# Retrieval shares on 128 partitions, held gathers, late expert weights, and half of the query masks inside the loop

### Which function is being tuned?

```python
# retrieval: 4 banks, 16 heads of 16, softmax over the banks as weights
sigma_q = elu_plus_one(q)
a_unnorm = einsum('bhsd,nhde->nbhse', sigma_q, memories)
norm = einsum('bhsd,nhd->nbhs', sigma_q, memory_norms)
a = a_unnorm / clip(norm, 1e-6, None)[..., None]
a = a * (memory_norms.sum(axis=(1, 2)) >= 1e-6)[:, None, None, None, None]
combined = einsum('nbhse,hn->bhse', a, softmax(bank_weights, axis=-1))
x = x + combined @ Wo.T
# paged attention: 8 query heads, 4 groups of keys, window of 128, queries normed and rotated
q, k = rope(rms(q)), rope(rms(k))
k_blocks = k_blocks.at[blk, :, off, :].set(k)          # new rows go over the cached ones
scores = where(allowed, einsum('bghtd,bgsd->bghts', q, k_all) * SCALE, -inf)
o = einsum('bghts,bgsd->bghtd', softmax(scores), v_all)
```

### What does the change do?

The two halves of the shares stand on the two halves of the 128 partitions, so clip, reciprocal, scaling and split are done once for both; the constants are doubled for it. The quarter of `sig4` that stays on its own partitions is copied by ScalarE, and 24 DMAs in another order copy the rest. The first set of gathers stops after five until these 24 have landed. The DMA of the experts' weights waits for the end of the second set of gathers. In the paged head only the first half of the queries is turned and masked ahead of the loop, by ScalarE alone; the second half is turned behind the first scores and masked by VectorE and ScalarE in the iterations 1 and 2. Some buffers move. Left out of the diff: the constants on the host, and `nb` from 64 to 128 rows.

```diff
+            nb = slice(0, P)
             bw, own = const("bw_all")[nb], const("bw_own")[nb]
@@ -1078,9 +1079,11 @@
         expo = cut(work, 1024, 1024).rearrange("p (r t) -> p r t", r=2)
-        rnorm = work[0:NBANK * NH, 10240:11264]
+
+        rnorm = cut(work, 10240, HALF)
         sel_r = split_buf("select", wmid_at, 0, 1024).rearrange("p (i o) -> p i o", i=NH // 2)
-        rnorms = split_buf("shares_split", work_at, 2048, 2048).rearrange("p (s t) -> p s t", s=2)
+        rnorms = split_buf("shares_split", work_at, 2048, 2 * HALF).rearrange("p (s t) -> p s t", s=2)
+        SHARE = [slice(n * NBANK * NH, (n + 1) * NBANK * NH) for n in range(2)]
         LIN = [(c, n) for c in range(KC) for n in range(2)]
@@ -1096,9 +1099,9 @@
                 for c in range(KC):
-                    mm = nc.tensor.matmul(ps[0:NBANK * NH, n, :], nrc[:, c, :], sig[:, c, n * HALF:(n + 1) * HALF],
+                    mm = nc.tensor.matmul(ps[SHARE[n], 0, :], nrc[:, c, :], sig[:, c, n * HALF:(n + 1) * HALF],
                                           start=(c == 0), stop=(c == KC - 1))
-                mm.then_inc(sem("lin_norm"), 1)
+            mm.then_inc(sem("lin_norm"), 1)
@@ -1109,13 +1112,12 @@
             pe.wait_ge(sem("sel_ready"), 1)
+            pe.wait_ge(sem("lin_share"), 1)
             for u, (i, n) in enumerate(PAIRS):
-                pe.wait_ge(sem("lin_share"), n + 1)
                 if u >= 4:
...
                 for part in range(2):
-                    mm = nc.tensor.matmul(ps[:, 4 + u % 4, :], sel_r[0:NBANK * NH, i, :],
-                                          rnorms[0:NBANK * NH, part, n * HALF:(n + 1) * HALF],
+                    mm = nc.tensor.matmul(ps[:, 4 + u % 4, :], sel_r[SHARE[n], i, :], rnorms[SHARE[n], part, :],
                                           start=(part == 0), stop=(part == 1))
@@ -1155,21 +1157,20 @@
             sigma(3)
-            for n in range(2):
-                h = slice(n * HALF, (n + 1) * HALF)
-                dve.wait_ge(sem("lin_norm"), n + 1)
-                nc.vector.tensor_scalar(rnorm[:, h], ps[nb, n, :], 1e-6, None, ALU.max).then_inc(sem("lin_inv"), 1)
-                dve.wait_ge(sem("lin_inv"), 2 * n + 1)
-                nc.vector.reciprocal(rnorm[:, h], rnorm[:, h]).then_inc(sem("lin_inv"), 1)
-                dve.wait_ge(sem("lin_inv"), 2 * n + 2)
-                dve.wait_ge(sem("lin_coef"), 5)
-                nc.vector.tensor_scalar(rnorm[:, h], rnorm[:, h], coef[nb], None, ALU.mult).then_inc(sem("lin_scale"), 1)
-                dve.wait_ge(sem("lin_hi"), n + 1)
-                nc.vector.tensor_tensor(rnorms[nb, 1, h], rnorm[:, h], rnorms[nb, 0, h].bitcast(F32), ALU.subtract)\
-                    .then_inc(sem("lin_share"), 1)
+            dve.wait_ge(sem("lin_norm"), 1)
+            nc.vector.tensor_scalar(rnorm, ps[:, 0, :], 1e-6, None, ALU.max).then_inc(sem("lin_inv"), 1)
+            dve.wait_ge(sem("lin_inv"), 1)
+            nc.vector.reciprocal(rnorm, rnorm).then_inc(sem("lin_inv"), 1)
+            dve.wait_ge(sem("lin_inv"), 2)
+            dve.wait_ge(sem("lin_coef"), 5)
+            nc.vector.tensor_scalar(rnorm, rnorm, coef, None, ALU.mult).then_inc(sem("lin_scale"), 1)
+            dve.wait_ge(sem("lin_hi"), 1)
+            nc.vector.tensor_tensor(rnorms[:, 1, :], rnorm, rnorms[:, 0, :].bitcast(F32), ALU.subtract)\
+                .then_inc(sem("lin_share"), 1)
             for u, (i, n) in enumerate(PAIRS):
                 dve.wait_ge(sem("lin_spread"), u + 1)
-                dve.wait_ge(sem(f"lin_rep{i // 4}"), 16 * 16)
+                dve.wait_ge(sem(f"lin_rep{i // 4}"), 16 * 12)
+                dve.wait_ge(sem("lin_own"), 4 * (i // 4) + 4)
                 if u >= 8:
@@ -1189,10 +1190,14 @@
                 nc.scalar.activation(expo[:, u % 2, :], neg[:, u % 2, :], ACT.Exp).then_inc(sem("lin_exp"), 1)
-            for n in range(2):
-                h = slice(n * HALF, (n + 1) * HALF)
-                act.wait_ge(sem("lin_scale"), n + 1)
-                nc.scalar.activation(rnorms[nb, 0, h], rnorm[:, h], ACT.Copy).then_inc(sem("lin_hi"), 1)
+
+            for c in range(KC):
+                act.wait_ge(sem("lin_sig"), 2 * c + 2)
+                for r in range(4):
+                    q = slice(32 * r, 32 * r + 32)
+                    nc.scalar.activation(sig4[q, 4 * c + r, :], sig[q, c, :], ACT.Copy).then_inc(sem("lin_own"), 1)
+            act.wait_ge(sem("lin_scale"), 1)
+            nc.scalar.activation(rnorms[:, 0, :], rnorm, ACT.Copy).then_inc(sem("lin_hi"), 1)
             for u, (c, n) in enumerate(BATCH):
@@ -1208,10 +1213,10 @@
         qtok = cut(wmid, 3072, 2048).rearrange("p (g f) -> p g f", g=NT)
-        raw_q = cut(work, 0, 2048).rearrange("p (g k f) -> p g k f", g=NT, k=8)
-        sqr_q = cut(work, 2048, 2048).rearrange("p (g k f) -> p g k f", g=NT, k=8)
-        turns_q = cut(work, 4096, 2048).rearrange("p (m g k f) -> p m g k f", m=4, g=4, k=8)
-        turns_k = cut(work, 6144, 1024).rearrange("p (m g k f) -> p m g k f", m=4, g=4, k=GRP)
+        raw_q = cut(work, 4096, 2048).rearrange("p (g k f) -> p g k f", g=NT, k=8)
+        sqr_q = cut(work, 6144, 2048).rearrange("p (g k f) -> p g k f", g=NT, k=8)
+        turns_q = cut(wbig, 0, 2048).rearrange("p (m g k f) -> p m g k f", m=4, g=4, k=8)
+        turns_k = cut(wmid, 2048, 1024).rearrange("p (m g k f) -> p m g k f", m=4, g=4, k=GRP)
         tables = cut(wmid, 5120, 1024).rearrange("p (u m g f) -> p u m g f", u=2, m=4, g=NT)
@@ -1291,17 +1296,15 @@
                         mm.then_inc(sem("page_proj"), 1)
-            for n in range(2):
+
+            def queries(n):
                 pe.wait_ge(sem("page_rot"), n + 3)
...
                     for g in range(4 * n, 4 * n + 4):
-                        tr = nc.tensor.transpose(ps[:, 2 * hh + n, (g % 4) * P:(g % 4 + 1) * P],
+                        tr = nc.tensor.transpose(ps[:, 6 * n + hh, (g % 4) * P:(g % 4 + 1) * P],
                                                  qtok[:, g, hh * P:(hh + 1) * P], ident)
                     tr.then_inc(sem("page_qt"), 1)
-            pe.wait_ge(sem("page_qm"), 16)
-            pe.wait_ge(sem("page_table"), 10 + B // 4)
-            pe.wait_ge(sem("page_token"), 1)
@@ -1315,6 +1318,8 @@
                     pe.wait_ge(sem("page_exp"), 2 * b - 2)
+                if b == B // 2:
+                    pe.wait_ge(sem("page_qm"), 16)
                 j = slice(32 * (b % 4), 32 * (b % 4) + 32)
@@ -1335,6 +1340,8 @@
                     pe.wait_ge(sem("page_lT"), q4)
+                else:
+                    pe.wait_ge(sem("page_qm"), 16)
                 for a in range(2):
@@ -1361,8 +1368,13 @@
+            queries(0)
+            pe.wait_ge(sem("page_qm"), 8)
+            pe.wait_ge(sem("page_table"), 10 + B // 4)
+            pe.wait_ge(sem("page_token"), 1)
             keys(0)
             scores(0)
+            queries(1)
             for b in range(B + 2):
@@ -1392,12 +1404,10 @@
                     rotate(dve, name, n)
-            for n in range(2):
-                dve.wait_ge(sem("page_qt"), 2 * n + 1)
-                for g in range(GRP):
-                    nc.vector.tensor_scalar(qmask[:, 16 * n:16 * n + 16, g, 0, :],
-                                            ps[:, n, :].rearrange("p (b t) -> p b t", t=S),
-                                            const("quad16")[:, g:g + 1], None, ALU.mult).then_inc(sem("page_qm"), 1)
+            def late_masks(g):
+                dve.wait_ge(sem("page_qt"), 3)
+                nc.vector.tensor_scalar(qmask[:, B // 2:B, g, 0, :], ps[:, 6, :].rearrange("p (b t) -> p b t", t=S),
+                                        const("quad16")[:, g:g + 1], None, ALU.mult).then_inc(sem("page_qm"), 1)
@@ -1425,6 +1435,9 @@
                     before(b)
+                if b in (1, 2):
+                    for g in (2 * b - 2, 2 * b - 1):
+                        late_masks(g)
                 if 1 <= b <= B:
@@ -1460,15 +1473,18 @@
                 copies("q", n, Q_AT, 0)
-            for n in range(2):
-                root("q", n)
-            act.wait_ge(sem("page_rot"), 4)
-            for n in range(2):
-                act.wait_ge(sem("page_qt"), 2 * n + 2)
+            def mask(n, hh, g):
+                act.wait_ge(sem("page_qt"), 2 * n + hh + 1)
+                nc.scalar.activation(qmask[:, B // 2 * n:B // 2 * (n + 1), g, hh, :],
+                                     ps[:, 6 * n + hh, :].rearrange("p (b t) -> p b t", t=S), ACT.Copy,
+                                     scale=const("quad16")[:, g:g + 1]).then_inc(sem("page_qm"), 1)
+
+            root("q", 0)
+            for hh in range(2):
                 for g in range(GRP):
-                    nc.scalar.activation(qmask[:, 16 * n:16 * n + 16, g, 1, :],
-                                         ps[:, 2 + n, :].rearrange("p (b t) -> p b t", t=S), ACT.Copy,
-                                         scale=const("quad16")[:, g:g + 1]).then_inc(sem("page_qm"), 1)
```

(33 more changed lines are left out.)

### What did one profiled run look like?

The page is one execution under the profiler, slowest core; times in us unless marked ns, Lnnn a source line. Parts: engine busy times, 40 slices in busy tenths (PEclk is TensorE's granted clock), DMA queues, the critical chain, the costliest instruction groups (busy, mean ns, idle before and its releaser), DMA issues.

```text
span 654.3 us, 10498 instructions
## 1 busy us (share of the span) xinstructions
PE 510.2 (78%) x4069; PEld 371.8 (57%) x4069; DVE 368.5 (56%) x784; ACT 235.7 (36%) x510; POOL 282.4 (43%) x263
## 2 busy tenths in 40 slices
PE   3976899999998999996965359476998873377675
PEld 1545558886876888665423126354766662366665
DVE  2645568885986776476364137944568354123231
ACT  6124863343433433355410013453455231033230
POOL 4034535553442322456277700577540107466660
PEclk9977699999998999996885559767999886599897
DMA  4980071000000000100079529110000002772326
GB/s 152 420 363 2 3 214 38 1 1 1 0 1 0 2 0 2 49 2 3 7 184 240 143 76 371 53 35 22 14 16 2 2 1 97 254 246 83 109 85 193
DMA packets 25376, 56.99 MB, mean 87 GB/s; under 512 B 4829, under 2 KB 17298, under 8 KB 24432
## 3 DMA queue, kind: packets, MB, share of 16 engines
q1 hardware_dynamic: 17776, 39.16, 17.7%
q0 software_dynamic: 7552, 17.16, 9.1%
HBM read 45.28 MB, written 12.37 MB: 88 GB/s over the span
## 4 chain that ended last, share of the span: by engine, by line
PE 28%; issue 7%; DVE 6%; another core or an unknown queue 4%; DMA 3%; POOL 3%; ACT 1%; SPq 0%; POOLq 0%; DVEq 0%; ACTq 0%
PE ps L1322 4%; PE ps L1708 2%; PE ps L1117 2%; DMA work<-sorted 2%; PE ps L1319 2%; PE ps L1734 1%; PE ps L403 1%; POOL sorted L1790 1%; PE ps L1332 1%; POOL chosen L1803 1%; DVE work L1270 1%; PE ps L1381 1%; PE ps L1127 1%; PE ps L691 1%
## 5 line engine op out<-in xcount | busy, mean ns | idle before, releaser
L691 PE MATMUL ps<-x_split,gate_up_split 128*128 128x512 f32 x408 | 102.8, 395 | 0.0
L691 PEld LDWEIGHTS ps<-x_split,gate_up_split 128*128 128x128 f32 x408 | 76.9, 189 | 18.9 <-issue 2.2
L884 POOL TENSOR_TENSOR gate_up_split<-wbig,gate_up_split 128x768 fp32r<-128x768 f32 (+1 forms) x25 | 43.9, 1758 | 73.1 <-ACT gate_up_split L824 73.1
L1924 POOL DMA_INDIRECT work<-new_kv,prepi x40 | 43.1, 1078 | 49.5 <-DMA new_kv<-work 38.3
L715 PE MATMUL ps<-hidden_split,down_split 128*128 128x512 f32 x168 | 46.4, 406 | 7.5 <-ACT hidden_split L873 6.0
L890 POOL TENSOR_TENSOR down_split<-wbig,down_split 128x384 fp32r<-128x384 f32 (+1 forms) x25 | 29.4, 1174 | 50.4 <-ACT down_split L831 50.3
L1924 POOL DMA_INDIRECT work<-in_cache_dram,prepi x40 | 38.5, 963 | 20.1 <-issue 11.9
L806 DVE TENSOR_TENSOR hidden_split<-work,hidden_split 128x512 fp32r<-128x512 f32 x34 | 29.9, 881 | 23.1 <-ACT hidden_split L873 23.1
L873 ACT ACTIVATE hidden_split<-work 128x512 fp32r<-128x512 f32 x34 | 21.4, 631 | 56.6 <-DVE work L801 56.6
L715 PEld LDWEIGHTS ps<-hidden_split,down_split 128*128 128x128 f32 x168 | 32.3, 194 | 15.9 <-issue 8.8
L1803 POOL DMA_INDIRECT chosen<-work x31 | 30.9, 997 | 22.6 <-ACT work L1779 12.1
(11 more groups left out here) (312 smaller groups left out, 1202.9 us busy)
## 6 DMA issues: line engine op xcount, KB each, us to landing
wbig<-in_wE_dram SPq DMA_DIRECT2D x1, 6528.0 KB, 19.2
wbig<-in_wF_dram SPq DMA_DIRECT2D x1, 4992.0 KB, 21.1
wbig<-work SPq DMA_DIRECT2D x32, 128.0 KB
sorted<-wmid SPq DMA_DIRECT2D x1, 3999.0 KB, 15.4
wbig<-in_wG_dram SPq DMA_DIRECT2D x1, 3072.0 KB, 28.0
work<-chosen SPq DMA_DIRECT2D x8, 256.0 KB, 5.1
work<-sorted SPq DMA_DIRECT2D x1, 1935.0 KB
small<-in_small_dram SPq DMA_DIRECT2D x1, 1614.0 KB, 7.2
```

The costliest lines, as they stand in the source:

```text
L691: mm = nc.tensor.matmul(o, gus[:, w % 2, a, 2 * m + k, :], xs[:, b, k, n * HALF:(n + 1) * HALF], start=(k == 0 and a == b), stop=(k == KC ...
L884: nc.gpsimd.tensor_tensor(gus[:, k % 2, 1, 0:self.gu_chunks], self.gate_up[:, :, j * P:(j + 1) * P], gus[:, k % 2, 0, 0:self.gu_chunks].bi ...
L1924: return nc.gpsimd.indirect_dma_start(dst, None, table, bass.IndirectOffsetOnAxis(ap=rows.bitcast(U32), axis=0), **({} if bound is None el ...
```

### How long did it take before?

| | |
|---|---|
| median of 3 runs | 658.6 us (657.28 to 660.65) |
| the profiled execution, its own time | 656.54 us |
| its span in the trace | 654.3 us |
| PE busy | 510.2 us (78%) |
| PE weight loads busy | 371.8 us (57%) |
| DVE busy | 368.5 us (56%) |
| POOL busy | 282.4 us (43%) |
| ACT busy | 235.7 us (36%) |
| mean granted clock of TensorE | 0.87 |

### Faster or slower?

Run time went up by 0.73%.

The changed kernel took 664.01 us (median of 33 runs, 658.84 to 670.04), the kernel before in the same rounds 659.19 us (654.94 to 665.85): a ratio of 1.0073, 95% interval 1.0052 to 1.0095. It became slower by 0.7%. The profiled execution has a span of 663.9 us.

A forecast was written before the change was run, and what follows sets the result against it. The prediction took waits, not work, to bound the kernel where the change acts. First keys 23 us earlier, less 3.6 us added to the loop, gave about 19 us saved: 639 us, 629 to 653 in 8 of 10 cases.

The forecast's parts named there:

- 24 replica DMAs instead of 32, with the gathers held, land by 350, 15 us earlier: Retrieval: dropping 8 replica DMAs and the gathers' traffic, at 0.7 us an issue, lands the sigma replicas at 350, not 365.4.
- One pass of clip and reciprocal for both halves, shares ready near 345.6: Retrieval, VectorE: shares pass once instead of twice, saving one reciprocal of 3.35 us; the one share is ready at about 345.6.
- Sixteen pairs and four memory products in some 22 us: Retrieval, after the replicas land: this work takes some 22 us at the low clock.
- The retrieval ends about 22 us earlier, if the unnamed wait goes too: End of the retrieval: about 22 us earlier, provided VectorE's wait of some 12 us until 381.9 also goes.
- the likeliest case: Whole kernel: 639 us, with the retrieval about 22 us shorter; faster by over 0.5% was given 0.87.
- strongest way to the other side: Retrieval: release hangs on the gathers' end, so it stands until 401, 19 us later; kernel about 673 us; slower side 0.08.
- The gathers bound the second set, first keys near 405: Paged head: 35 gathers run until about 396, second set moves up 17 us, first keys near 405 instead of 428.3.
- Late masks and turns of the queries put 3.6 us into the loop: Paged loop: late masks add about 2.6 us and late transposes about 1 us.
- Late expert weights cost nothing: Experts' weights: they land near 490 and are not needed by then in full, so no cost was counted.

### Why was the prediction wrong?

**The main cause.** The change stops the indirect gathers of cached rows after five of 40 until the replicas of the sigmas have landed: a hold. Once GpSimd has issued a gather every 1.25 us for a while, the counts that TensorE adds to a semaphore behind a finished matmul reach ScalarE and VectorE late, by up to 27 us, and the waits for them end only 3 to 8 us after the last gather. The hold moved that last gather from 374.4 to 392.9 us. By 374.4 us the retrieval had only half of its last projection left; then it waited 22.2 us for a count, and it ended at 402.8 us instead of 398.0. With the hold taken out the kernel took 657.7 us (ratio 0.9984 to the kernel before), with the hold alone put into the kernel before 670.6 us (ratio 1.0110). The whole change took 664.0 us, a ratio of 1.0073. Why gathers delay the counts is not shown.

**24 replica DMAs instead of 32, with the gathers held, land by 350, 15 us earlier.** Right: the gathers that wait for them restarted at 350.3. The issues began at 332.6 and not 331.6, and took 0.63 us each and not 0.7. (At 0.7 us, 24 issues from 331.6 on end at 348.4, not 348.6.)

**One pass of clip and reciprocal for both halves, shares ready near 345.6.** Right: VectorE's last step of it ran from 344.0 to 344.7.

**Sixteen pairs and four memory products in some 22 us.** Nearly right: they ran from 344.9 to 368.5, 23.7 us, with a granted clock of 0.50 from 350 to 363 us.

**The retrieval ends about 22 us earlier, if the unnamed wait goes too.** This is the step that failed: the retrieval ended 4.8 us later. The amount of work was sized well: with the gathers moved behind the retrieval x was complete at 374.7, and with a gather only every 2.55 us at 372.8, against 398.0 before. But the likeliest case assumed that a wait of some 12 us which the profile could not name would go, and gave no reason. It did not go: the 22.2 us of TensorE stood in its place. The rows did show that it ended 7.5 us after the last gather was issued, and the prediction's strongest way to the other side was built on just that, with a chance of 0.08, which was far too low. A wait that bounds the stage and has no name is not a gap to be subtracted.

**That way's own sum: the release hangs on the end of the gathers, the kernel takes 673 us.** Its mechanism was right and its size too large by 9 us. It let the whole retrieval stand until 401, 19 us late, and took about 5 us off for the shorter head. The release came at 395.9, 3.1 us behind the last issue at 392.9, and by then TensorE had half of the projection done, so x was complete only 4.8 us later than before. The 4.7 us that the head won came back in the loop, as told below.

**The gathers bound the second set, first keys near 405.** Wrong in the changed kernel: the second set began at 418.6 and not near 396, since it puts in new keys that are computed from x, and it waited for these; the first keys came at 428.4. This step rested on the failed one.

**Late masks and turns of the queries put 3.6 us into the loop.** About right as far as it can be read: with the head put back as before the loop was 4.5 us shorter and the head 4.7 us longer, and the time was the same, 663.5 us. Part of the 4.5 us can be the granted clock of the loop, 0.75 with the late masks and 0.84 without.

**Late expert weights cost nothing.** They landed at about 508 us, not near 490, since all behind the retrieval was later than forecast; the first instruction on them came at 515.7. Nothing speaks against the step: the kernel without the hold had them late as well and equals the kernel before. They were not tried alone.

### What carries over to other kernels?

When every engine of a stage stands idle and the profile names no releaser, look at what had been finished long before, and which engine is busy with something unrelated: compare the end of the product with the start of its reader, and the end of the wait with the end of each stream of work beside it. Before moving a run of indirect gathers, ask which short chain of TensorE and its readers it will lie beside. Here, moving them later moved the end of the chain with them (402.8 us where it had been 398.0); moving them behind it freed the chain (374.7) but cost more behind it (674.2 us in all); gathers at half the rate freed it too (372.8) but lasted so long that the kernel took 685.0 us. None of the kernels tried beat the kernel before by more than the noise. And the head that became 4.7 us shorter by putting its work into the loop won nothing in the time of the kernel.

### What did the runs show of the hardware?

**TensorE's counts were late, those of VectorE and ScalarE were not.** In the changed kernel VectorE's last product ended at 366.53 and TensorE took it at 366.58; ScalarE's copy that began at 395.94 ended at 396.54, and TensorE went on at 396.60. TensorE's counts came in the order of its work: the fourth memory product's at 395.9, then those of the projection's first two quarters at 399.4 and 399.5, though these had been computed by 374.4.

The Trainium skill, "Perfetto Trace Analysis", section "Tensor Engine Instruction (MATMUL, LD_WEIGHTS)", says that the end of a matmul in the profile is worked out from its size, and that the semaphore is pushed only once PSUM has acknowledged the writes. The traces agree as far as they go: the fourth memory product has an end in every record, and its count was recorded 0.05 us behind it with a gather every 2.55 us and 27.4 us behind it in the changed kernel. When PSUM had acknowledged stands in no record, so it stays open whether the writes or the counts themselves were held up.

**It needs the rate and some time.** At 1.25 us a gather, the first late count of the changed kernel came some 13 us after the gathers had begun again; with the hold taken out it came some 24 us after their start. At 2.55 us none came late in the retrieval or the head. With the gathers behind the retrieval, the first 14 of them came one in 1.45 us on average beside the head, and no count was late there. Gathers with nearly all their rows skipped (33 GB/s, but as many packets) made the delays smaller and did not end them. So bytes are not needed; issues and packets were not told apart.

**Records go missing in the same stretches.** Each gather adds 16 to its semaphore when it lands, which is 128 in 10 us at one gather in 1.25 us. The changed kernel's trace has records of 30 of them from 350 to 360 us and of 24 from 360 to 370; with a gather every 2.55 us it has 63 and 65, which is all of them at that rate. What carries such counts and their records seems to be at its limit there; that is inferred, not shown. The Trainium skill, "NOTIFIC — the notification-queue block", section "7.1 Overflow: three behaviours, one of which stalls the engine", says that a full queue of records can drop them or, in one setting, hold up the engine that writes them. Missing records agree with the first. Whether anything like the second has a part in the late counts stays open: no run here can tell a delay made by recording from one that is there without it, since every timed run of this case has a recorded span.
